# A gated attention and mixture of experts: last residuals first, low parts of two expert weights on TensorE, another opening of the tile loop

## The diff under test

It puts the last batch's coefficients and residuals ahead of the searches for the two best experts and of the first choice. The first choice, the counting of the first group and the comparing of its one-hots come in another order beside the searches; the multiplication by token numbers (`named`) follows the second choice. Low parts of experts 4 and 5 are made by TensorE: the identity times the weights, less the identity times the high part, into PSUM; ScalarE copies them out. They lie in TensorE's order around `place`. GpSimd makes the high part of expert 2 in ScalarE's place, and computes the gap ahead of a product of the layernorm. VectorE's remaining low parts and the first `wo_low` lie ahead of the first two tiles, the fourth normalising behind the first silu, the second transposing of rows one group of products earlier, and TensorE's warm-up matmuls are fewer ahead of the loop and more among the last logits. The one-hots are compared as before. Left out here: declarations, and the small waits that follow from the above.

```diff
+        PE_LOWS = (4, 5)
+        ps_low = [bank[i] for i in (0, 1, 5, 7)]
         ps_cT, ps_q, ps_k = bank[4], bank[5], bank[4]
-        ps_logit = [bank[5 if i // KT in (1, 3) and i < NT - 1 else 7][:, i * E:(i + 1) * E] for i in range(NT)]
+        ps_logit = [bank[(7, 5, 5, 3 if i < NT - 1 else 7)[i // KT]][:, i * E:(i + 1) * E] for i in range(NT)]
         ps_xT = [bank[{NT - 7: 0, NT - 5: 1, NT - 3: 0, NT - 2: 1}.get(i, 6)] for i in range(NT)]
...
             x1_means(3 * KT, NT)
-            pool.wait_ge(s_x1, KT + 2)
-            pool.wait_ge(s_sc, 2 * KT + 3)
+            split_high(2)
+            pool.wait_ge(s_fore, 1)
             low_quarter(pool, 2, 0)
             low_quarter(pool, 2, 1)
-            pool.wait_ge(s_x1, 2 * KT)
-            pool.wait_ge(s_sc, 3 * KT + 1)
+            pool.wait_ge(s_split, 2)
             low_quarter(pool, 2, 2)
             low_quarter(pool, 2, 3)
-            pool.wait_ge(s_x1, 2 * KT + 2)
-            pool.wait_ge(s_sc, 3 * KT + 3)
-            low_quarter(pool, 3, 0)
-            low_quarter(pool, 3, 1)
-            pool.wait_ge(s_x1, 3 * KT)
-            low_quarter(pool, 3, 2).then_inc(s_part, 1)
             pool.wait_ge(s_kc, B)
...
+            pool.wait_ge(s_x1, NT)
+            low_quarter(pool, 3, 0)
+            low_quarter(pool, 3, 1)
+            low_quarter(pool, 3, 2).then_inc(s_part, 1)
...
             pool.wait_ge(s_sq, NT)
-            inverse_root(1, 0, NT, rstd[:, :])
-            pool.tensor_tensor(extra[:, :, 2 * TOP_K + 1], mean2[:, 0, :], rstd[:, :], ALU.mult)
-            pool.tensor_copy(extra[:, :, 2 * TOP_K], rstd[:, :])
+            rstd = extra[:, :, 2 * TOP_K]
+            inverse_root(1, 0, NT, rstd)
             pool.wait_ge(s_tp, B + 1)
             link(pool.tensor_tensor(gap[:, :], top[:, :, 0], top[:, :, 1], ALU.subtract))
-            pool.tensor_tensor(gap[:, :], gap[:, :], rstd[:, :], ALU.mult).then_inc(s_gap, 1)
+            pool.tensor_tensor(gap[:, :], gap[:, :], rstd, ALU.mult).then_inc(s_gap, 1)
+            pool.tensor_tensor(extra[:, :, 2 * TOP_K + 1], mean2[:, 0, :], rstd, ALU.mult)
             pool.tensor_copy(extra[:, :, TOP_K:2 * TOP_K], index[:, :, 0:TOP_K]).then_inc(s_norm, 1)
...
+            def low_out(q):
+                e, c = PE_LOWS[q // DC], q % DC
+                act.wait_ge(s_lp, q + 1)
+                if c == DC - 1:
+                    act.wait_ge(s_split, e)
+                ins = act.activation(wi_lo[:, e, c, :], ps_low[c][:, :], ACT.Copy)
+                ins.then_inc(s_split if c == DC - 1 else s_lpc, 1)
...
                 for k in range(KT):
-                    exp(b, k)
+                    if b < B - 1 or k < KT - 1:
+                        exp(b, k)
                     if b == 2 and k == 0:
...
                     turned(KT * b + k - LAG)
+                    if b == B - 1 and k == KT - 2:
+                        exp(b, k + 1)
                     variance(KT * b + k - LAG)
-                    if k < 2:
-                        split_hi(b, k)
+                    if b == B - 1 and k < 2:
+                        split_hi(SCRAP_AT[1], k)
             split_hi(C_AT, 0)
             turned(NT - 5)
+            split_hi(C_AT, 1)
             turned(NT - 4)
             variance(NT - 5)
-            split_hi(C_AT, 1)
             turned(NT - 3)
             variance(NT - 4)
+            variance(NT - 3)
             turned(NT - 2)
-            variance(NT - 3)
+            variance(NT - 2)
             turned(NT - 1)
-            variance(NT - 2)
             variance(NT - 1)
...
             act.activation(table_trial[:, :], tgates[:, 0:1], ACT.Silu)
-            for e in PROB_AT:
-                split_hi(e, 0)
-                split_hi(e, 1)
+            for q in range(DC - 1):
+                low_out(q)
+            split_hi(PROB_AT[0], 0)
+            split_hi(PROB_AT[0], 1)
             act.wait_ge(s_gap, 1)
...
             act.dma_start(extra_v, extra[:, :, :]).then_inc(s_ext, 16)
+            low_out(DC - 1)
+            split_hi(PROB_AT[1], 0)
+            split_hi(PROB_AT[1], 1)
+            for q in range(DC, 2 * DC):
+                low_out(q)
...
             wo_high(0, expert(0))
-            for j in range(ROW_BUFS):
+            def normalise(j):
...
                                bias=xg[:, j, D + 2 * TOP_K + 1:D + 2 * TOP_K + 2]).then_inc(s_nm, 1)
-                if j < 2:
-                    rows_out(j)
+            normalise(0)
+            rows_out(0)
+            normalise(1)
+            rows_out(1)
+            normalise(2)
             for j in range(TILES):
...
                 silu(j)
+                if j == 0:
+                    normalise(ROW_BUFS - 1)
                 if 0 < j and not last:
...
                     pe.wait_ge(s_qc, B)
-                elif i in (2 * KT, 3 * KT, NT - 1):
-                    pe.wait_ge(s_tp, i // KT - 1 + i // (NT - 1))
+                elif i == 3 * KT:
+                    pe.wait_ge(s_t2, NT)
+                elif i == NT - 1:
+                    pe.wait_ge(s_tp, 1)
                 for c in range(DC):
...
+            def low(q):
+                e, c = PE_LOWS[q // DC], q % DC
+                if q == 0:
+                    pe.wait_ge(s_less, 1)
+                    pe.wait_ge(s_xTc, NT)
+                    pe.wait_ge(s_tp, B + 1)
+                if c == 0:
+                    pe.wait_ge(s_hi[e], 1)
+                if q >= DC and c < DC - 1:
+                    pe.wait_ge(s_lpc, c + 1)
+                if q >= DC and c == DC - 1:
+                    pe.wait_ge(s_split, PE_LOWS[0] + 1)
+                pe.matmul(ps_low[c][:, :], ident[:, :], wi_sb[:, e, c, :], start=True, stop=False)
+                pe.matmul(ps_low[c][:, :], minus_eye[:, :], wi_hi[:, e, c, :], start=False, stop=True)\
+                  .then_inc(s_lp, 1)
...
                 if g == 0:
-                    pe.wait_ge(s_t2, NT - 1)
                     pe.wait_ge(s_oh, 1)
...
                     if g == 1 and i % KT == 0:
+                        if i > a:
+                            low(DC)
                         pe.wait_ge(s_oh, i // KT)
...
                     pe.wait_ge(s_t2, NT - 1)
-                    warm(bank[2], 3)
-                if i >= NT - 6:
-                    warm(bank[2], 2)
-                if i == NT - 5:
+                if i >= NT - 7:
+                    warm(bank[2], 2 if i < NT - 5 else 3)
+                if i == NT - 2:
                     count(0)
             route(NT - 1)
-            pe.wait_ge(s_t2, NT)
-            warm(bank[3], 4)
             count(1)
...
+            for q in range(DC - 1):
+                low(q)
             place(0)
...
-            pe.wait_ge(s_t2, NT)
             pe.wait_ge(s_tend, 1)
             pe.matmul(ps_tile, first_tile[0:1, :], ones[0:1, 0:1], start=True, stop=True).then_inc(s_tile, 1)
+            low(DC - 1)
             place(1)
...
                 for n, (xs, ws) in enumerate(((xgT_hi, wi_hi), (xgT_hi, wi_lo), (xgT_lo, wi_hi))):
+                    if n == 1 and j == 0:
+                        rows_turn(1)
                     if n == 2:
-                        if j == 0:
-                            rows_turn(1)
                         pe.wait_ge(s_gTl, j + 1)
...
+            for q in range(DC + 1, 2 * DC):
+                low(q)
             pe.wait_ge(s_wo, 16 * E)
             pe.wait_ge(s_slot, 1)
-            warm(ps_y[0], 20)
+            warm(ps_y[0], 6)
             pe.wait_ge(s_eid, 1)
+            pe.wait_ge(s_lpc, 2 * (DC - 1))
+            pe.wait_ge(s_split, PE_LOWS[1] + 1)
             this = expert(0)
...
+            def of_pairs(t, a, z):
+                return bcast(t[:, a:z, :].rearrange("p i c -> p (i c)").unsqueeze(1), [P, P, (z - a) * TOP_K])
+            def compared(g, a, z):
+                n = slice((a - GROUPS[g][0]) * TOP_K, (z - GROUPS[g][0]) * TOP_K)
+                for which, of in ((1, column_of), (0, lane_of)):
+                    at = step(dve.tensor_tensor(onehots_of(which, g)[:, :, n], lane_rep[:, :, n], of_pairs(of, a, z),
+                                                ALU.is_equal))
+                return at
+            def named(g, a, z):
+                columns = onehots_of(1, g)[:, :, (a - GROUPS[g][0]) * TOP_K:(z - GROUPS[g][0]) * TOP_K]
+                dve.tensor_tensor(columns, columns, of_pairs(token1, a, z), ALU.mult).then_inc(s_oh, 1)
...
-                n = slice((a - GROUPS[g][0]) * TOP_K, (z - GROUPS[g][0]) * TOP_K)
-                full = [P, P, (z - a) * TOP_K]
-                def of_pairs(t):
-                    return bcast(t[:, a:z, :].rearrange("p i c -> p (i c)").unsqueeze(1), full)
-                columns = onehots_of(1, g)[:, :, n]
-                at = step(dve.tensor_tensor(columns, lane_rep[:, :, n], of_pairs(column_of), ALU.is_equal))
-                dve.tensor_tensor(onehots_of(0, g)[:, :, n], lane_rep[:, :, n], of_pairs(lane_of), ALU.is_equal)
-                need(at)
```

(48 more changed lines are left out.)

## The computation

```python
# _layernorm, top_k and softmax as usual; B, S, D = 4, 512, 512; E, K, M = 8, 2, 256
p = softmax(where(mask, -inf, (ctx @ Wq.T + bq) @ (ctx @ Wk.T + bk).T * H ** -0.5 * _layernorm(x)))
x = x + tanh(g_xattn[0]) * p
xf = _layernorm(x).reshape(-1, D)
top_logits, top_idx = top_k(xf @ w_gate, K)
weights = softmax(top_logits)
# each token's rows, sorted by expert, through ragged products:
inter = silu(sorted_x @ wi_0[e]) * (sorted_x @ wi_1[e])
out_sorted = inter @ wo[e]
# back to the tokens' order, summed over the K experts with their weights
x = x + tanh(g_ffn[0]) * out
```

## Where the time went without the edit

| | us |
|---|---|
| three timed runs, median | 298.22 (297.06 to 299.32) |
| the profiled execution: time, span | 296.55, 294.6 |
| TensorE, VectorE, ScalarE, GpSimd busy | 273.4, 204.7, 180.6, 149.5 |
| the last four residuals on VectorE | 64.33 to 67.07 |
| the last variance on ScalarE ends | 72.87 |
| the counting of the second group on TensorE begins | 74.74 |
| the slots are copied on VectorE | 83.58 |
| the first gather on GpSimd begins | 87.05 |

### One profiled run, no edit

The page is one execution under the profiler, slowest core; times in us unless marked ns, Lnnn a source line. Parts: engine busy times, 40 slices in busy tenths (PEclk is TensorE's granted clock), DMA queues, the critical chain, the costliest instruction groups (busy, mean ns, idle before and its releaser), DMA issues.

```text
span 294.6 us, 5537 instructions
## 1 busy us (share of the span) xinstructions
PE 273.4 (93%) x1361; PEld 201.4 (68%) x1361; DVE 204.7 (69%) x528; ACT 180.6 (61%) x402; POOL 149.5 (51%) x179
## 2 busy tenths in 40 slices
PE   6889999999887799999999999999999999999960
PEld 2343466668534588888888888888888888888730
DVE  0879989999968667676767666676757575767510
ACT  3799998889922455656464746465655555555620
POOL 8234875290836234645555554546464646443342
PEclk9999999999759999999999999999999999999996
DMA  5999999959946316545646656554737545635400
GB/s 166 358 351 360 346 348 388 369 213 316 349 144 157 98 9 135 89 100 88 130 75 136 104 107 111 107 88 101 124 72 120 97 108 83 130 78 71 57 10 0
DMA packets 31821, 46.35 MB, mean 157 GB/s; under 512 B 5868, under 2 KB 16880, under 8 KB 31792
## 3 DMA queue, kind: packets, MB, share of 16 engines
q0 software_dynamic: 9008, 19.32, 35.3%
q1 hardware_dynamic: 19760, 26.54, 26.5%
q10 hardware_dynamic: 3024, 0.15, 0.6%
HBM read 28.62 MB, written 19.21 MB: 162 GB/s over the span
## 4 chain that ended last, share of the span: by engine, by line
PE 79%; DVE 7%; issue 5%; POOL 3%; ACT 2%; DMA 1%; POOLq 1%; DVEq 0%; ACTq 0%
PE bank L987 36%; PE bank L1013 18%; PE bank L968 6%; PE bank L825 4%; PE bank L997 3%; PE bank L788 2%; PE bank L865 2%; PE bank L852 2%; DVE wo_sb L1128 2%; PE bank L812 1%; PE bank L835 1%; PE bank L815 1%; DMA xg<-normed_rows,slot_row 1%; DVE wi_lo L307 1%; PE bank L834 1%
## 5 line engine op out<-in xcount | busy, mean ns | idle before, releaser
L514 POOL DMA_INDIRECT out_dram<-y_sb,slot_row x39 | 63.5, 1628 | 84.0 <-ACT y_sb L752 57.4
L1367 DVE TENSOR_TENSOR wo_lo<-wo_sb,wo_hi 128x512 fp32r<-128x512 f32 x76 | 49.2, 689 | 44.7 <-ACT wo_hi L737 44.7
L737 ACT ACTIVATE wo_hi<-wo_sb 128x512 fp32r x76 | 43.8, 623 | 42.2 <-PE bank L1013 38.3
L506 POOL DMA_INDIRECT xg<-normed_rows,slot_row x39 | 40.3, 1033 | 19.9 <-issue 15.6
L987 PE MATMUL bank<-wi_hi,xgT_hi 128*128 x156 | 45.6, 414 | 0.9 <-ACT xgT_hi L720 0.9
L987 PE MATMUL bank<-wi_lo,xgT_hi 128*128 x156 | 42.8, 396 | 0.0
L987 PE MATMUL bank<-wi_hi,xgT_lo 128*128 x156 | 42.5, 393 | 0.0
L727 ACT ACTIVATE gate<-bank 128x256 f32<-128x256 f32 x39 | 15.1, 386 | 39.7 <-PE bank L987 39.7
L987 PEld LDWEIGHTS bank<-wi_lo,xgT_hi 128*128 128x128 f32 x156 | 29.4, 188 | 6.8
L987 PEld LDWEIGHTS bank<-wi_hi,xgT_lo 128*128 128x128 f32 x156 | 29.2, 188 | 6.9
L987 PEld LDWEIGHTS bank<-wi_hi,xgT_hi 128*128 128x128 f32 x156 | 26.4, 189 | 4.7 <-issue 1.1
(11 more groups left out here) (165 smaller groups left out, 462.8 us busy)
## 6 DMA issues: line engine op xcount, KB each, us to landing
wi_sb<-in_L_ffn_wi_dram SPq DMA_DIRECT2D x16, 512.0 KB, 9.7
normed_rows<-wo_sb SPq DMA_DIRECT2D x4, 1024.0 KB, 8.9
out_dram<-wo_sb SPq DMA_DIRECT2D x4, 1024.0 KB, 10.5
wo_sb<-in_L_ffn_wo_dram SPq DMA_DIRECT2D x8, 512.0 KB, 8.5
wo_sb<-in_x_dram SPq DMA_DIRECT2D x3, 1024.0 KB, 10.0
before_hi<-in_ctx_dram SPq DMA_DIRECT2D x4, 256.0 KB, 9.2
wo_sb<-in_x_dram SPq DMA_DIRECT2D x2, 512.0 KB, 6.4
xg<-normed_rows,slot_row POOLq DMA_INDIRECT x39, 4.2
```

The source lines that it names most:

```text
L506: pool.indirect_dma_start(xg[:, q, :], None, rows, bass.IndirectOffsetOnAxis(ap=slot_row[:, j:j + 1], axis=0)).then_inc(s_g[q], 16)
L514: pool.indirect_dma_start(out, bass.IndirectOffsetOnAxis(ap=slot_row[:, j:j + 1], axis=0), y_sb[:, j % 2, :], None, bounds_check=tokens - ...
L737: act.activation(wo_hi[:, c, :], wo_sb[:, bass.ds(e, 1), c, :].rearrange("p a d -> p (a d)"), ACT.Copy).then_inc(s_woh, 1)
L1367: dve.tensor_tensor(wo_lo[:, c, :], wo_sb[:, bass.ds(e, 1), c, :].rearrange("p a d -> p (a d)"), wo_hi[:, c, :], ALU.subtract).then_inc(s_ ...
```

## Timing with the edit

Slower: a run takes 2.4% more time than it did.

| | before | after |
|---|---|---|
| timed runs, median, us | 298.45 | 309.77 (305.5, 305.99, 313.56, 314.43) |
| ratio, with its 95% interval | | 1.0241 (1.017 to 1.0312) |
| the profiled execution: time, span, us | 296.55, 294.6 | 305.5, 303.4 |
| last four residuals start | 64.33 | 62.64 |
| last variance ends | 72.87 | 73.73 |

The kernel became slower by 2.4%.

What follows compares the result with a forecast made beforehand. It took the start of the loop of 39 tiles to bound the time, with the slots releasing the first gather: +3.1 us at the first tile, -2.3 us in its opening, about +1 us, so 299.2 us (296.2 to 302.0).

Steps and rivals of the forecast that it cites:

- +3.1 us at the first tile of the loop: Start of the loop: the first tile starts near 96.3 us, against 93.21 us before.
- -2.3 us between the first and the second: The loop's opening: the second tile follows the first sooner, as VectorE's low parts no longer precede the first combine.
- about 88.5 us: Ahead of the first gather: the slots are copied near 88.5 us, where they were at 83.6 us.
- which line would bind: Ahead of the loop: the slots, not the stored extras, release the first gather, near 90 us where it was 87.
- A low part was priced at 1.1 us: On TensorE: a full-precision matmul of 512 columns, 0.86 us, and a rounded one, 0.23 us.
- The loop of 39 tiles: The loop itself stays as it is; the time changes by the shift of the second tile's first matmuls, before at 99.66 us.
- 5.5 us in all: TensorE's line to the slots: three low parts ahead of the first placing, one between the placings, one inside the second.
- the ranks come perhaps 0.5 us earlier: Ahead of the slots: ranks perhaps 0.5 us earlier, the last variance ending only 1 to 2 us earlier.
- only 1.7 us earlier and not 4: Before the searches: the last residuals, moved ahead of two searches and the choice of experts, end some 4 us earlier.
- The way that the prediction gave to the other side: Ranks come 3 us earlier, slots late by only 2 us, time 296.5 us; faster by over 1% had chance 0.13.
- worth about 2.3 us: The loop's opening: TensorE's wait while VectorE puts 3.0 us of low parts ahead of the first combine.
- the forecast 0.8 us: Net of +3.1 us at the first tile and -2.3 us in its opening, given as about +1 us.

## Looking back

### Why the prediction was wrong

The prediction was 299.2 us (296.2 to 302.0), "within 1%"; measured were 309.77 us as the median, 305.5 us in the profiled execution, 2.4% slower. It forecast +3.1 us at the first tile of the loop, -2.3 us between the first and the second. The traces show +8.7 and +0.1 us, and the slots at 93.58 us where about 88.5 us was forecast.

**The main cause: eight low parts on TensorE, five of them in its line to the slots.** With their matmuls left out of the changed kernel, its ratio to the kernel before fell from 1.0241 to 1.0063, and the span from 303.4 to 296.9 us. With them put into the kernel before, and six warm-up matmuls ahead of the loop for 20, the ratio was 1.024, as much as the whole change: the first tile started 4.3 us later, and another 2.9 us of the span arose in the opening, where the clock was low; whether the low parts or the fewer warm-up matmuls brought it down there stays open. The subtractions on VectorE that they replace ran in the kernel before where nothing in the trace waits for them: six of the eight among nine such quarters from 86.04 to 91.5 us, while VectorE had to wait for the first gathered rows anyway, the other two at 74.60 us, beside the placing. What their leaving gives back is that the last quarters need no longer stand in the opening of the loop (below).

**Right:** which line would bind. The slots took over from the stored extras as what releases the first gather, as said; the chain of waits, which is the work that ended last, ran through every low part ahead of them. A low part was priced at 1.1 us, and 1.09 us it is at full clock. The loop of 39 tiles indeed stayed as it was: its second tile started 8.8 us later, and the span grew by 8.8 us.

**The step that failed first: the price of five low parts, "5.5 us in all".** They took 7.8 us. The granted clock had fallen to 0.50 (1.2 GHz) about 0.5 us into the 2.35 us from 74.64 to 77.00 us in which TensorE was idle ahead of the second counting. The first two low parts ran at it, 2.34 and 2.03 us, until it rose near 82 us. The window of the kernel after in which it fell (busy times of TensorE, its weight loads, VectorE, ScalarE and GpSimd, then the granted clock):

```profile
75.00:76.00 1.00, 0.00 (x0) 0.00 (x0) 0.96 (x8) 1.00 (x2) 0.84 (x3) 0.56 1.04 393
```

The Trainium skill ("TensorE: Matmul & The Clock Gate", "What's actually happening") says that "the default state is throttled, and activity releases the throttle"; in this stretch the trace agrees, as the clock fell in the idle time and came back after 5 us of matmuls without a break (77.00 to 82 us). But idle time alone does not tell when it falls. In the kernel before, it fell while placing matmuls kept TensorE busy, and was at 0.50 from 78 to 86 us:

```profile
77.00:78.00 1.00, 1.00 (x6) 0.64 (x5) 1.00 (x4) 1.00 (x3) 0.92 (x2) 0.63 1.07 414
78.00:79.00 1.00, 1.00 (x6) 0.45 (x4) 1.00 (x2) 1.00 (x3) 1.00 (x1) 0.50 1.04 404
```

There it cost nothing that shows, as placing and warm-up matmuls ran in it, and the placing took 4.00 and 4.28 us all the same. What the prediction lacked is that its low parts, put there, are matmuls that the clock does touch: 1.91 us at the lower level for one of full precision that took 0.86 us at the higher. With ten warm-up matmuls in the idle time the profiled execution had the clock at 1.00 and the slots 1.9 us earlier, but two others took 306.2 and 306.4 us, and the kernel's ratio, 1.0279, was no better.

**The second: "the ranks come perhaps 0.5 us earlier".** The second counting began 2.26 us later. The last residuals began only 1.7 us earlier and not 4, as VectorE waited 1.95 us for ScalarE's last exponential. Then the third warm-up matmul per step, and the first counting (0.82 us) that now stands ahead of transposing the last tile, pushed that transposing from 70.23 to 71.76 us and the last variance from 72.87 to 73.73 us. VectorE waited 1.93 us for that counting, and had 2.4 us of comparing one-hots to do before its last searches. With the first counting one tile earlier the idle time ahead of the second fell from 2.35 to 0.87 us and the ratio from 1.0241 to 1.0188; the intervals overlap, so its share stays open. The late counting costs little by itself: without the low parts' matmuls it began as late, at 76.87 us, and the first tile came only 1.0 us later than in the kernel before. The slots were copied 2.8 us later there (86.37 against 83.58 us), but the first gather, which had waited for the extras before, began only 0.7 us later. With the low parts the slots release the gather, and every delay of the counting reaches it. The way that the prediction gave to the other side, ranks 3 us earlier, had the sign wrong (and by its own terms, 5.5 us less 3, left the slots late by 2.5 us and not 2).

**The third: "worth about 2.3 us" for the opening of the loop.** The new order works: at full clock the second tile followed the first by 4.85 us, against 6.45 us before, so 1.6 us and not 2.3; that was measured in the changed kernel with 12 warm-up matmuls ahead of the loop. In the changed kernel itself, with six warm-up matmuls for 20, it followed by 6.59 us: behind idle times of 1.57 and 0.88 us the clock was low again from about 102.4 to 105.8 us, and the first tile's twelve products took 4.2 us where they take 3.0 us at full clock. In the execution with 12 that gain was lost ahead of the first tile, where the clock was low from about 87 to 97 us.

These add up: 2.3 us (clock in the low parts), 2.8 us (ranks 2.3 us late and not 0.5 early) and 2.4 us (opening) are 7.5 us, the ranks the largest of them; with the forecast 0.8 us that is 8.3 us of the 8.8 us by which the span grew. Most of the rest lies behind the first gather, where the three low parts behind the slots are felt. ScalarE copies them out before it rounds the first wo and normalises the first rows:

```profile
97.52 0.60 ACT L624 ACTIVATE wi_lo<-bank 128x512 fp32r<-128x512 f32 x1 [0.50 <-PE bank L934]
98.45 1.15 ACT L761 ACTIVATE wo_hi<-wo_sb 128x512 fp32r x2 [0.33 <-issue]
99.51 0.80 ACT L786 ACTIVATE xg<-xg 128x512 f32<-128x512 f32 x1
```

So the normalising began 4.57 us behind the start of the first gather; in the kernel before it was 3.75 us, and in the changed kernel without the low parts' matmuls 3.55 us.

**Still open:** what makes the clock fall in one execution here and in the next there. Executions of one and the same kernel, that with ten warm-up matmuls ahead of the second counting, had mean clocks of 0.966 and 0.988, with times 3 us apart.

### What to carry to other kernels

Before work is handed from an engine that waits anyway to another, ask whose line sets the next release: eight subtractions of VectorE, 0.61 us each, delayed nothing that the trace shows, and the same work on TensorE, 8.7 us at full clock (eight at 1.09), cost 6.5 us of the span. Price work put behind an idle time of TensorE at both clocks, and look whether the work that stood there was one that the clock does not touch. When a group's counting is moved later in an in-order queue, look who waits for its result at once: here VectorE stood still for 1.93 us.

### What the runs showed of the hardware

The placing matmuls took the same time at either level of the granted clock. These are windows of two kernels, each over the first sixteen placing matmuls, in the kernel without the low parts' matmuls (4.02 us from 78.03 us, clock 0.50) and in the one with warm-up matmuls ahead of the counting (4.02 us from 81.23 us, clock 1.00):

```profile
78.00:82.00 4.00, 3.97 (x17) 2.30 (x17) 3.18 (x12) 3.05 (x6) 3.35 (x9) 0.50 0.86 310
```

```profile
81.00:85.00 4.00, 4.00 (x18) 2.28 (x16) 0.70 (x2) 3.49 (x8) 1.78 (x6) 1.00 0.35 133
```

A placing matmul of 128 columns takes 0.25 us here in both, where transposes of 128 columns took 0.11 us at full clock. Its operands are read from one-hots that lie 16 elements of two bytes apart, so reading them, as the moving operand or as the weights, may be what limits it; no run changed their layout. The Trainium skill ("SBUF — State Buffer", "Door 1: The DMA port swizzle") states that each access that crosses to a new 16-byte line pays a penalty; the constant 0.25 us fits that, without proving it.

A full-precision matmul of 512 columns took 0.86 us against 0.23 us of a rounded one at full clock, near four times. By the Trainium skill ("FP8 and Floating Point Precision", "TensorE Precision Notes") true FP32 makes four passes; the trace agrees.
